# Two of the four transfers that gather a group's last step: from SP's queue to ScalarE's

### Which function is being tuned?

```python
def scan_fn(carry, drive):                       # 64 steps, one after the other
    q, p = carry                                 # 32 x 512 each
    q, p = _rk4_step(q, p, drive, coupling, bias)  # 4 stages, each tanh(q_s) @ coupling.T
    return ((q, p), q)
...
def bitlinear158(x, w):                          # rows of x: one (sequence, step) each
    xn = simple_rmsnorm(x)                       # needs the sum of squares of the row
    xq = activation_quant(xn)                    # needs the largest magnitude of the row
    return jnp.einsum('bsd,od->bso', xq, weight_quant(w))
...
x = x + bitlinear158(gelu(bitlinear158(trace, w1)), w2)
x = x + _L1_ffn_ref(_L1_cond_ref(x, ...), ...)
```

### What does the change do?

For the last step of a group (`t == TS - 1`) SP sends only the first two of the four transfers. ScalarE sends the other two from its own queue, in the next group's slot 0, right behind its square of the clipped state and ahead of the rest of that slot (`square_qk`, `round_h`, the two tanh). They count on the same semaphore. ScalarE first waits for the semaphores for which SP waits. The other three steps of a group are gathered as before.

```diff
 def gather(t):
     hold(sp, ("q_clipped", step_of(n, t + 1)))
-    for j in range(J):
+
+    for j in range(J if t < TS - 1 else J // 2):
         sp.dma_start(q_tok[B * t:B * t + B, NJ * j:NJ * j + NJ],
                      q_ring[B * j:B * j + B, t, :]).then_inc(S["q_gathered"], 16)
...
 def group(n, kind):                                    # ScalarE's stream
     rec, last, up, down, att = parts(kind)

+    def gather_last():
+
+        wait(act, "q_rounded", at(n, 1, 1, 0))
+        wait(act, "q_absmax", at(n, 1, 1, 0))
+        wait(act, "q_clipped", step_of(n, 0))
+        for j in range(J // 2, J):
+            act.dma_start(q_tok[B * (TS - 1):B * TS, NJ * j:NJ * j + NJ],
+                          q_ring[B * j:B * j + B, TS - 1, :]).then_inc(S["q_gathered"], 16)
+
...
         if kind < 2:
             prepare(SLOTS * kind + s)
+        if up and s == 0:
+            gather_last()
 
         if att and s == 0:
             square_qk(0)
```

### What does the profiler show before the change?

The page is one execution under the profiler, slowest core; times in us unless marked ns, Lnnn a source line. Parts: engine busy times, 40 slices in busy tenths (PEclk is TensorE's granted clock), DMA queues, the critical chain, the costliest instruction groups (busy, mean ns, idle before and its releaser), DMA issues.

```text
span 853.7 us, 47643 instructions
## 1 busy us (share of the span) xinstructions
PE 793.4 (93%) x18860; PEld 567.1 (66%) x18860; DVE 685.4 (80%) x2863; ACT 494.3 (58%) x1350; POOL 213.0 (25%) x322
## 2 busy tenths in 40 slices
PE   4988998999999999999999999999999998889996
PEld 2545566767776766767777776767774557778862
DVE  3799888989998898989899998989983236678757
ACT  1589565666675666666666766656676423223315
POOL 1000113233324233232333243232335331000000
PEclk9999899999999999999999999999999999999999
DMA  6944111111111111111111011111113121111145
GB/s 183 353 139 156 27 29 35 25 45 33 46 27 48 28 40 44 24 46 25 46 35 48 24 47 43 25 46 25 35 35 92 40 55 49 39 34 40 33 173 197
DMA packets 51380, 53.62 MB, mean 63 GB/s; under 512 B 10508, under 2 KB 36108, under 8 KB 50700
## 3 DMA queue, kind: packets, MB, share of 16 engines
q1 hardware_dynamic: 51212, 51.03, 20.0%
HBM read 34.21 MB, written 12.58 MB: 55 GB/s over the span
## 4 chain that ended last, share of the span: by engine, by line
PE 64%; DVE 12%; issue 7%; DMA 6%; ACT 4%; POOL 3%; SPq 3%; DVEq 0%; POOLq 0%; ACTq 0%
PE PS L1098 58%; DMA q_tok<-q_ring 4%; SPq L339 2%; PE PS L1296 2%; DMA big<-in_w_T 2%; PE PS L1244 2%; DVE z L891 1%; DVE qT L900 1%; DVE cubic L841 1%; PE PS L1215 1%; ACT tanhT L661 1%; ACT wo L502 1%; PE PS L1321 1%; DVE big L741 1%; POOL small L418 1%
## 5 line engine op out<-in xcount | busy, mean ns | idle before, releaser
L1098 PE MATMUL PS<-W_c,tanhT 128*32 128x128 f32 x8192 | 276.2, 275 | 32.9 <-ACT tanhT L661 19.8
L1098 PEld LDWEIGHTS PS<-W_c,tanhT 128*32 128x32 f32 x8192 | 220.4, 110 | 68.8 <-ACT tanhT L661 55.0
L1098 PE MATMUL PS<-W_x,arena 128*32 128x256 f32 (+1 forms) x3088 | 217.8, 381 | 1.4 <-ACT arena L584 1.4
L661 ACT ACTIVATE tanhT<-qT 128x64 f32<-128x64 f32 x510 | 102.3, 247 | 195.4 <-DVE qT L900 194.1
L1098 PEld LDWEIGHTS PS<-W_x,arena 128*32 128x32 f32 (+1 forms) x3088 | 96.3, 110 | 39.4 <-issue 2.2
L444 POOL TENSOR_TENSOR small<-small,minus_half 128x16 f32<-128x16 f32 x32 | 95.6, 2989 | 3.6 <-POOL small L440 2.0
L900 DVE STREAM_TRANSPOSE qT<-z 128x64 f32<-128x64 f32 x384 | 69.6, 219 | 0.0
L891 DVE TENSOR_TENSOR z<-PS,cubic 128x64 f32<-128x64 f32 x288 | 51.0, 218 | 22.4 <-PE PS L1098 17.8
L841 DVE SCALAR_TENSOR_TENSOR cubic<-sq,z 128x128 f32<-128x128 f32 x192 | 54.5, 284 | 16.9 <-ACT sq L495 16.9
L1098 PE MATMUL PS<-wo,arena 128*32 128x512 bf16 x1024 | 66.9, 379 | 0.6 <-ACT arena L571 0.6
L1098 PE MATMUL PS<-wo,r1T 128*32 128x512 bf16 x1024 | 67.4, 379 | 0.0
(11 more groups left out here) (148 smaller groups left out, 1326.9 us busy)
## 6 DMA issues: line engine op xcount, KB each, us to landing
big<-in_w_T SPq DMA_DIRECT2D x2, 4096.0 KB, 17.6
arena<-in_x SPq DMA_DIRECT2D x64, 64.0 KB, 2.1
q_tok<-q_ring SPq DMA_DIRECT2D x256, 16.0 KB, 1.8
x_tok<-in_x SPq DMA_DIRECT2D x64, 64.0 KB, 1.9
x_dram<-x SPq DMA_DIRECT2D x64, 64.0 KB, 1.9
v_dram<-v_tok SPq DMA_DIRECT2D x64, 64.0 KB, 1.9
W_x<-v_dram SPq DMA_DIRECT2D x64, 64.0 KB, 2.2
big<-x_dram SPq DMA_DIRECT2D x2, 2048.0 KB, 12.3
```

Source lines behind the costliest of these rows:

```text
L661: nc.scalar.activation(tanhT[:, half(i)], qT[:, half(i)], ACT.Tanh, scale=RATE[stage] if stage < 3 else 1.0).then_inc(S["tanh_ready"], 1)
L1098: return nc.tensor.matmul(o, a, b, start=start, stop=stop)
```

### What were the times without the change?

| | |
|---|---|
| time, median of 3 runs (lowest to highest) | 858.56 us (853.45 to 859.83) |
| the profiled execution: its time / its span | 855.7 us / 853.7 us |
| PE busy | 793.4 us (93%) |
| DVE busy | 685.4 us (80%) |
| ACT busy | 494.3 us (58%) |
| share of the chain that ended last: DMA `q_tok<-q_ring` / SP's issues at L339 | 4% / 2% |
| issues of `q_tok<-q_ring`, all on SP's queue | 256, 16 KB each, median 1.8 us to landing |

### What was predicted before the run?

TensorE was taken to bound the groups, with the change acting at one of its few holes. 17 us lost against 13 us won made 4 us more, forecast 862 us, hardly a change, range 849 to 873 us.

### Did it help?

New time over old: 1.0128, so slower.

With the change the kernel takes 865.18 us (863.44 to 866.09), the kernel before in the same runs 858.37 us: 1.0128 times as long, 95% interval 1.0087 to 1.0168, or 6.8 us more. The ratios and intervals of this document leave out the two executions of the kernel before that were in a slower state (863.91 and 864.01 us).

What follows compares the result with a forecast made beforehand.

Steps and rivals of the forecast that it cites:

- The prize: Slot 2: VectorE's gather wait nearly ends, saving TensorE's 13.4 us idle behind the late tanh, 1.3 us in each of 10 groups.
- The price: Slot 0: two issues ahead of ScalarE's tanh take 1.2 us, some 0.2 us hidden; TensorE 1.0 to 1.1 us later.
- Where the price falls: Wait moves from slot 2 to slot 0, in nearly all 16 groups, also those that never waited: 17 us lost.
- The rival: Two queues issuing hinder each other, 0.9 us per ScalarE issue: 27 us lost, about 872 us; slower by over 1%: 0.33.

### Why the prediction held, and where a term was off

The main cause: ScalarE's two issues stand in its in-order stream ahead of the work on which TensorE depends in slot 0, and they delay it by 1.47 us; on the mean of the 11 groups from the third read of the gathered rows to the fourteenth, a group gets longer by 1.46 us than it is without any wait for the gather (39.09 us against 37.63 us). The earlier gather gives back 1.6 us, but only in the 8 to 10 groups of 16 that had waited. The kernel went from 858.37 to 865.18 us, within the forecast range of 849 to 873 us, 3 us above the likeliest time of 862 us. It is 1.3% slower (0.9 to 1.7%): the forecast had given the largest chance, 0.50, to a time within 1% and 0.33 to one slower by more.

- **The prize.** The forecast took TensorE's idle time behind the late gather, 13.4 us in 10 groups, as all that could be won. With the two transfers left out and ScalarE left alone, 12 groups took 451.3 us instead of 464.0 us, 12.7 us less, and the attention stage began 15.3 us earlier. The prize is real and a little larger than forecast: a group that waited was 1.6 us longer than one that did not, where TensorE's idle time behind the tanh gave 1.3 us.

- **The price.** The forecast priced an issue on ScalarE by an issue on SP, 0.6 us, and let the running square hide 0.2 us of the two: 1.0 to 1.1 us a group. Measured were 1.46 us. This is the mis-sized term, in both its parts. The two issues took 1.30 us instead of 1.2 us: the first of a pair 0.51 to 0.53 us, the second 0.71 to 0.87 us (13 pairs), so that the median of 0.65 us below stands between two kinds. And the square hid nothing: without the issues the next activation starts 0.21 us after the square's start, with them 1.66 us after it. The 1.66 us are 0.17 us up to the first issue, 1.30 us of issues and 0.19 us from their end to the activation. The two lines of the issues, with shortest, median and longest duration in ns:

```profile
L340 SPq DMA_DIRECT2D q_tok<-q_ring x224: 507/590/1891, 39.5 to 645.0; - x112
L537 ACTq DMA_DIRECT2D q_tok<-q_ring x32: 514/653/962, 55.9 to 645.1; - x32
```

- **Where the price falls.** The forecast said that the wait moves from slot 2 to slot 0 and that the groups pay too that had never waited. The trace of after shows it in one number: from one read of the gathered rows to the next, intervals of 37.6 and 39.2 us became a uniform 39.1 us. A group that had waited is as long as before, one that had not is 1.5 us longer. For 12 groups this is 12 x 1.46 = 17.5 us lost (468.6 - 451.3 = 17.3 by the traces) and 12.7 us won, 4.6 us in the sum; the forecast had 17 lost, 13 won, 4 in the sum for all 16. Over the whole recurrence, up to the start of the attention stage, the first trace of each kernel gives 21.0 us lost (696.4 - 675.4), 15.3 us won (690.7 - 675.4) and 5.7 us in the sum. Both terms were some 2 to 4 us low, the loss more than the prize, so that the sum came nearer than its terms; that is luck. Within the loss, too, two errors worked against each other: each group pays 1.46 us and not 1.1, but TensorE waits behind ScalarE's issues in 14 groups (19.2 us) and hardly in the other two (0.6 us), not in all 16.

- **What the forecast did not have.** In the slot behind the last group ScalarE's delay (there 1.85 us) makes GpSimd's power of 2.9 us start late, and the scale of the gathered rows has to wait for its end. From the last clip of the state to the attention stage the kernel took 52.3 us, with the last group's gather back on SP 50.8 us, and before 50.8 to 51.8 us in three traces: 0.5 to 1.5 us more for the change.

- **The rival.** The forecast named two queues in each other's way as the way to a clearly slower kernel. With six small activations in place of the two issues, and nothing in ScalarE's queue, the groups still took 38.83 us, 1.20 us over groups that neither wait nor are held, just as much as the activations had delayed TensorE's transposes; so held time is the cause. Whether SP's issues beside them lengthen ScalarE's is open. With one transfer on ScalarE and three on SP its issue took 0.51 us, no longer than SP's first of a group before (0.52 us); but ScalarE's second of two took 0.76 us in one group of the trace, where SP's second of that group before, with ScalarE issuing none, took 0.58 us (and 0.90 us in two other groups). So two queues may cost each other some 0.2 us a group, an estimate from these rows, where the rival needs 0.6 us; no run lets ScalarE issue two while SP issues none.

- **A page on this.** The Trainium skill, in "DMA: Bandwidth & Descriptors", section "Issuing engines are not separate DMA queues", says that issuing on several engines at once saves only the sequencer's time to start a transfer, usually small beside the transfer. The trace fits the first half: a transfer landed no sooner from ScalarE's queue (a median 2.0 us from issue to landing) than from SP's (1.8 us). It does not fit the second: issues of 0.51 and 0.76 us were a quarter and more than a third of the 2.0 us to landing, and on the engine that took them over they were nearly the whole loss.

What stays open: why the gather lands in time in some groups and late in others, which differ from run to run; why the second of ScalarE's issues is longer than the first; and the share of 6.8 us that belongs to the stage behind the recurrence, where one trace of after took 166.5 us and three of before 163.0 to 168.9 us. Up to that stage the traces alone show 5.7 to 7.0 us, about the 6.8 us of the times.

### What carries over to other kernels?

A transfer that ScalarE issued cost its in-order stream the whole time of the issue and a little more, here 0.68 us for one and 1.46 us for two, so ask what stands behind it in that stream and who waits for that, before asking how much earlier the transfer lands. Where a wait occurs in some rounds only, a remedy that costs the same in every round has to be counted over all rounds. A prize is measured quickly by leaving the work out: here it was 1.1 to 1.2 us a group on the mean of waiting and other groups, less than two issues cost (1.46 us). One issue (0.68 us) fits into it in the trace, with groups of 38.3 us instead of 38.8 us, but the time of that kernel, 853.89 us beside 854.98 us of before, shows no sure gain.

### What did the runs show of the hardware that was not expected?

The same attention and output work, from the start of the attention stage to the end, took 162.2 to 171.9 us in eight traces, and not in the order of the changes. The granted clock of TensorE differs there. In the windows below (start and end, length, busy time of PE, PEld, DVE, ACT and POOL, then PEclk, the granted clock) the first line is of before, 163.0 us to the end, the second of the kernel with two transfers left out, 171.9 us:

```profile
690.70:810.00 119.30, 109.14 (x2387) 91.08 (x2386) 83.31 (x140) 35.33 (x47) 10.01 (x19) 0.99 0.15 42
```

```profile
678.00:800.00 122.00, 110.86 (x2249) 92.39 (x2249) 79.32 (x134) 34.55 (x45) 9.82 (x16) 0.92 0.13 37
```

With a mean of 0.99 or 0.92 granted, part of the stretch ran at the lower of the two levels, 1.2 GHz. The eight traces fall in line: in order of length, 162.2, 163.0, 163.9, 165.0, 166.5, 168.9, 170.3 and 171.9 us, the mean clock granted in the first 120 us of the stage was 0.99, 0.99, 0.97, 0.97, 0.94, 0.94, 0.93 and 0.91. As an estimate from these rows, 0.08 less of the clock in 120 us is 9.6 us; the last of these is 8.9 us longer than the second. So by this estimate the lower clock hid about half of the prize of the run with two transfers left out: 15 us earlier at the start of the stage, 7 us in the time. What decides the clock there was not settled. In a kernel like this a change of 1% is better read from the length of the groups in the trace than from the time alone.
